# First token half's output projection, gate and norm moved beside the last inverse transforms, in a language-model tower kernel

### Which function is being tuned?

```
u = silu(x @ u_w.T + u_b);  v = silu(x @ v_w.T + v_b)      # x = layernorm(h), width D1 = 192
out = irfft(rfft(rpe) * rfft(v))[:n]                        # by matmuls with sine and cosine tables
out = (u * out) @ o_w.T + o_b
t = (x - out) @ t_w.T + t_b
h = h + silu(t / (norm(t) / sqrt(192) + 1e-8))
h = h + layernorm(h) @ weight.T + bias                      # the result
```

### Which lines change?

TensorE transposes the gated products of a unit before the next unit's last group of matmuls instead of after it (for the last unit, after its first group). The first half's output projections come before the fourth unit and its residual projection inside it. Output projections of the second half go to two banks. VectorE gates the first product before it forms the difference, and does the first half's branch sum and squares before the fourth unit's rows. The rest of the order on VectorE, ScalarE and GpSimd is new; of the four roots, the second half's first one moves from GpSimd to ScalarE and the first half's last one from ScalarE to GpSimd, so that ScalarE changes its function table three times instead of once. One copy of transposed columns moves from ScalarE to VectorE. Fillers in the tail are 10 instead of 28.

```diff
--- before.py
+++ after.py
@@ -56,6 +56,7 @@
 TOPK_OFF = float(NE)
 
 
+O3_BANKS = ((6, 6), (7, 6))
 SLICES = ((0, 4), (4, 6), (6, 8))
 E_PART = 1027
 LOW_CUTS = (1048, 1560, 2584)
@@ -522,13 +523,21 @@
                     nc.gpsimd.tensor_tensor(osp[:, NK + kt], osp[:, NK + kt], dst, ALU.add).then_inc(S("spectra1"), 1)
 
             pool.wait_ge(S("halves"), 1)
-            for a in range(2):
-                pool.wait_ge(S("t3_mean"), a + 1)
-                nc.gpsimd.tensor_tensor(st[:, 3, 8 * a:8 * a + 8], st[:, 1, 8 * a:8 * a + 8], halves[:], ALU.pow).then_inc(S("t3_root"), 1)
+            pool.wait_ge(S("t3_mean"), 1)
+            nc.gpsimd.tensor_tensor(st[:, 3, 0:8], st[:, 1, 0:8], halves[:], ALU.pow).then_inc(S("t3_root"), 1)
             rows = lambda t, a: t[:, 4 * a:4 * a + 4].rearrange("p j b c -> p j (b c)")
-            for a in range(2):
-                pool.wait_ge(S("h_new"), a + 1)
+
+            def biased(a):
+
                 nc.gpsimd.tensor_tensor(rows(x1, a), rows(h, a), spread(W("b4"), 1, 4), ALU.add).then_inc(S("h_biased"), 1)
+
+            pool.wait_ge(S("h_new"), 1)
+            pool.wait_ge(S("t3_sum"), 2)
+            biased(0)
+            pool.wait_ge(S("h_var"), 1)
+            nc.gpsimd.tensor_tensor(st[:, 3, 0:8], st[:, 2, 0:8], halves[:], ALU.pow).then_inc(S("h_std"), 1)
+            pool.wait_ge(S("h_centred"), 2)
+            biased(1)
             pool.wait_ge(S("w4_scaled"), 1)
             pool.wait_ge(S("h_biased"), 1)
             nc.gpsimd.tensor_tensor(rows(sq, 0), rows(xc, 0), rows(x1, 0), ALU.add).then_inc(S("final0"), 1)
@@ -965,13 +974,13 @@
                 n = 4 * blk + 2 * k
                 pe.wait_ge(S("yT3"), n + 2)
                 for c in range(3):
-                    ins = mm(ps[:, 6 + blk, 2 * k * P:2 * k * P + 2 * P], W("o3", c * P, (c + 1) * P), yT3[:, n:n + 2, c, :],
+                    ins = mm(ps[:, O3_BANKS[blk][k], 2 * k * P:2 * k * P + 2 * P], W("o3", c * P, (c + 1) * P), yT3[:, n:n + 2, c, :],
                              start=(c == 0), stop=(c == 2))
                 ins.then_inc(S("o3"), 1)
 
             def residual_projection(a):
 
-                pe.wait_ge(S("d3"), 2 * (a + 1))
+                pe.wait_ge(S("d3"), 4 * (a + 1))
                 for j in range(4):
                     ins = mm(ps[:, a, j * P:(j + 1) * P], tmp[:, (4 * a + j) * P:(4 * a + j + 1) * P], W("t3"))
                 ins.then_inc(S("t3"), 1)
@@ -998,20 +1007,21 @@
                     for s in range(2):
                         ins = mm(ps[:, 2 * (unit % 2) + s, 0:384], tk_s[:, s, kt, u * P:(u + 1) * P],
                                  osp[:, blk * NK + kt, s], start=(kt == 0), stop=(kt == NK - 1))
+                    if unit and kt == (NK - 2 if unit < 3 else 0):
+                        back_transposes(unit - 1)
+                    if unit == 3 and kt == 1:
+                        residual_projection(0)
                 ins.then_inc(S("inv"), 1)
-                if unit >= 1:
-                    back_transposes(unit - 1)
-            pe.wait_ge(S("uv_silu"), 2 * NT)
-            output_projection(0, 0)
-            output_projection(0, 1)
+                if unit == 2:
+                    pe.wait_ge(S("uv_silu"), 2 * NT)
+                    output_projection(0, 0)
+                    output_projection(0, 1)
+            output_projection(1, 0)
             back_transposes(NB * NU - 1)
-            output_projection(1, 0)
-            residual_projection(0)
             output_projection(1, 1)
             residual_projection(1)
-            keep_warm(24, 7)
             last_projection(0)
-            keep_warm(4, 7)
+            keep_warm(10, 7)
             last_projection(1)
 
 
@@ -1225,32 +1235,49 @@
                 dst = vs[:, V_TILES[n]] if n < NT else us[:, n - NT]
                 nc.scalar.activation(dst.rearrange("p (b c) -> p b c", b=B), ps[:, bank:bank + 2, 0:D1],
                                      ACT.Silu).then_inc(S("uv_silu"), 1)
+            part = lambda t, a: t[:, 4 * a:4 * a + 4]
+
+            def branch_square(a):
+
+                act.wait_ge(S("t3_sum"), a + 1)
+                nc.scalar.activation(part(sq, a), part(xc, a), ACT.Square).then_inc(S("t3_squared"), 1)
+
+            def branch_silu(a):
+
+                act.wait_ge(S("t3_scaled"), a + 1)
+                nc.scalar.activation(part(xc, a), part(xc, a), ACT.Silu).then_inc(S("t3_silu"), 1)
+
+            def last_square(a):
+
+                act.wait_ge(S("h_centred"), a + 1)
+                nc.scalar.activation(part(sq, a), part(xc, a), ACT.Square).then_inc(S("h_squared"), 1)
+
             for unit in range(NB * NU):
+                if unit >= 1:
+                    y_columns(2 * unit - 2)
+                    y_columns(2 * unit - 1)
+                if unit == 3:
+                    branch_square(0)
                 act.wait_ge(S("inv"), unit + 1)
                 if unit >= 1:
                     act.wait_ge(S("inv_read"), unit)
-                nc.scalar.copy(tmp[:, 0:384], ps[:, 2 * (unit % 2), 0:384]).then_inc(S("inv_even"), 1)
-                for k in range(2):
-                    if unit >= 1:
-                        y_columns(2 * (unit - 1) + k)
-            for n in range(2 * NB * NU - 2, 2 * NB * NU):
-                y_columns(n)
-            part = lambda t, a: t[:, 4 * a:4 * a + 4]
-            for a in range(2):
-                act.wait_ge(S("t3_sum"), a + 1)
-                nc.scalar.activation(part(sq, a), part(xc, a), ACT.Square).then_inc(S("t3_squared"), 1)
-            for a in range(2):
-                act.wait_ge(S("t3_scaled"), a + 1)
-                nc.scalar.activation(part(xc, a), part(xc, a), ACT.Silu).then_inc(S("t3_silu"), 1)
+                nc.scalar.copy(tmp[:, 512:896], ps[:, 2 * (unit % 2), 0:384]).then_inc(S("inv_even"), 1)
+            y_columns(2 * NB * NU - 2)
+            y_columns(2 * NB * NU - 1)
+            branch_silu(0)
             next_function(ACT.Sqrt)
-            for a in range(2):
-                act.wait_ge(S("h_centred"), a + 1)
-                nc.scalar.activation(part(sq, a), part(xc, a), ACT.Square).then_inc(S("h_squared"), 1)
-                act.wait_ge(S("T4"), a + 1)
-                nc.scalar.copy(xT[:, 512 * a:512 * a + 512], ps[:, 2 + a]).then_inc(S("xT4"), 1)
-            for a in range(2):
-                act.wait_ge(S("h_var"), a + 1)
-                nc.scalar.activation(st[:, 3, 8 * a:8 * a + 8], st[:, 2, 8 * a:8 * a + 8], ACT.Sqrt).then_inc(S("h_std"), 1)
+            last_square(0)
+            branch_square(1)
+            act.wait_ge(S("t3_mean"), 2)
+            nc.scalar.activation(st[:, 3, 8:16], st[:, 1, 8:16], ACT.Sqrt).then_inc(S("t3_root"), 1)
+            next_function(ACT.Silu)
+            branch_silu(1)
+            next_function(ACT.Sqrt)
+            last_square(1)
+            act.wait_ge(S("T4"), 2)
+            nc.scalar.copy(xT[:, 512:N], ps[:, 3]).then_inc(S("xT4"), 1)
+            act.wait_ge(S("h_var"), 2)
+            nc.scalar.activation(st[:, 3, 8:16], st[:, 2, 8:16], ACT.Sqrt).then_inc(S("h_std"), 1)
 
 
         @block.vector
@@ -1662,28 +1689,30 @@
             step(V.tensor_tensor(flat2(h), flat2(h), flat2(x1), ALU.add))
 
             dve.wait_ge(S("uv_silu"), 2 * NT)
-            for unit in range(NB * NU):
+
+            def inverse_rows(unit):
+
                 dve.wait_ge(S("inv_even"), unit + 1)
                 odd = ps[:, 1 + 2 * (unit % 2), 0:384]
                 if unit >= 1:
                     dve.wait_ge(S("yTp"), 2 * unit)
-                step(V.tensor_tensor(y3[:, 0], tmp[:, 0:384], odd, ALU.add))
-                V.tensor_tensor(y3[:, 1], tmp[:, 0:384], odd, ALU.subtract).then_inc(S("inv_read"), 1)
+                at = 4 * (unit // NU) + unit % NU
+                step(V.tensor_tensor(y3[:, 0], tmp[:, 512:896], odd, ALU.add))
+                V.tensor_tensor(y3[:, 0], y3[:, 0], us[:, at], ALU.mult).then_inc(S("y3"), 1)
+                V.tensor_tensor(y3[:, 1], tmp[:, 512:896], odd, ALU.subtract).then_inc(S("inv_read"), 1)
                 dve.wait_ge(S("inv_read"), unit + 1)
-                at = 4 * (unit // NU) + unit % NU
-                V.tensor_tensor(y3[:, 0], y3[:, 0], us[:, at], ALU.mult).then_inc(S("y3"), 1)
                 V.tensor_tensor(y3[:, 1], y3[:, 1], us[:, at + NU], ALU.mult).then_inc(S("y3"), 1)
 
-            def residual(a):
+            def residual(a, u):
 
                 lo, mid, hi = 512 * a, 512 * a + 2 * P, 512 * a + 4 * P
-                tiles = lambda v: v.rearrange("p (k t) -> p k t", t=P)
-                o3 = tiles(ps[:, 6 + a])
-                dve.wait_ge(S("o3"), 2 * (a + 1))
-                V.scalar_tensor_tensor(out=tiles(tmp[:, lo:mid][:, ::-1]), in0=tiles(xT[:, lo:mid]), scalar=W("ob"),
-                                       in1=o3[:, 1::2], op0=ALU.subtract, op1=ALU.subtract).then_inc(S("d3"), 1)
```

(49 more changed lines are left out.)

### Where does the old version spend its time?

The page is one execution under the profiler, slowest core; times in us unless marked ns, Lnnn a source line. Parts: engine busy times, 40 slices in busy tenths (PEclk is TensorE's granted clock), DMA queues, the critical chain, the costliest instruction groups (busy, mean ns, idle before and its releaser), DMA issues.

```text
span 364.6 us, 4490 instructions
## 1 busy us (share of the span) xinstructions
PE 314.7 (86%) x1632; PEld 177.5 (49%) x1644; DVE 235.8 (65%) x403; ACT 141.4 (39%) x235; POOL 108.6 (30%) x144
## 2 busy tenths in 40 slices
PE   1329878979989999989999999999989999899864
PEld 0105655633333444646864455556545556466732
DVE  1577798999989631365695455554757767753583
ACT  2013534541667677421455355553361110012240
POOL 5750100571661223100002212222002877900141
PEclk9999999999999999969699999999999999999998
DMA  7939500185000000000000000000000000000001
GB/s 254 317 91 426 233 0 0 23 138 102 1 3 2 3 3 0 2 0 2 0 1 2 0 0 3 0 0 2 1 2 0 0 2 0 0 0 0 3 0 58
DMA packets 6269, 15.23 MB, mean 42 GB/s; under 512 B 1384, under 2 KB 3816, under 8 KB 5608
## 3 DMA queue, kind: packets, MB, share of 16 engines
q1 hardware_dynamic: 5685, 14.41, 13.0%
q0 software_dynamic: 512, 0.53, 0.6%
q10 hardware_dynamic: 51, 0.01, 0.0%
HBM read 12.01 MB, written 0.52 MB: 34 GB/s over the span
## 4 chain that ended last, share of the span: by engine, by line
PE 66%; DVE 15%; POOL 7%; ACT 4%; DMA 4%; issue 3%; SPq 0%; DVEq 0%; POOLq 0%; ACTq 0%
PE ps L302 64%; DMA xc<-emb,idx_s 2%; DVE rw L1504 2%; POOL xc L393 2%; DMA arena<-arena 1%; PE ps L544 1%; DVE arena L1484 1%; POOL arena L518 1%; PE ps L959 1%; DVE xc L1308 1%; DVE st L1307 1%; DVE xc L1704 1%; POOL share L518 1%; DVE share L1474 1%; POOL share L519 1%
## 5 line engine op out<-in xcount | busy, mean ns | idle before, releaser
L1504 DVE TENSOR_REDUCE rw<-ps 128x1 f32<-128x512 f32 (+2 forms) x80 | 45.6, 627 | 5.9 <-PE ps L302 5.5
L1168 ACT ACTIVATE arena<-ps 128x1024 f32<-128x1024 f32 (+3 forms) x48 | 37.6, 812 | 28.7 <-PE ps L302 28.2
L302 PE MATMUL ps<-arena 96*128 96x512 bf16 (+7 forms) x192 | 42.9, 328 | 3.0 <-DVE rw L1504 1.9
L302 PE MATMUL ps<-bfc_s 128*128 128x512 bf16 (+2 forms) x168 | 42.9, 359 | 0.4 <-issue 0.2
L302 PE MATMUL ps<-xs,e_hi 128*128 128x512 f32 x96 | 41.3, 430 | 0.0
L1573 DVE TENSOR_TENSOR arena<-ps,arena 128x512 f32<-128x512 f32 x48 | 33.0, 691 | 11.6 <-ACT arena L1194 11.3
L302 PE MATMUL ps<-xs,e_lo 128*128 128x512 f32 x96 | 39.4, 410 | 0.0
L1194 ACT ACTIVATE arena<-ps 128x512 f32<-128x512 f32 x48 | 28.7, 598 | 26.5 <-PE ps L302 22.9
L302 PE MATMUL ps<-share,tu_s 128*128 128x384 f32 x96 | 32.5, 488 | 0.0
L302 PEld LDWEIGHTS ps<-arena 96*128 96x128 bf16 (+1 forms) x192 | 15.8, 98 | 30.4 <-DVE rw L1504 14.8
L302 PE MATMUL ps<-share,rp 128*128 128x256 f32 x14 | 8.5, 712 | 21.9 <-DVE share L1339 12.5
(11 more groups left out here) (256 smaller groups left out, 490.1 us busy)
## 6 DMA issues: line engine op xcount, KB each, us to landing
arena<-arena SPq DMA_DIRECT2D x24, 96.0 KB, 2.8
w<-wpack SPq DMA_DIRECT2D x1, 2089.0 KB, 10.5
arena<-tm SPq DMA_DIRECT2D x2, 1024.0 KB, 5.8
arena<-epack SPq DMA_DIRECT2D x1, 1540.0 KB, 11.1
arena<-rope SPq DMA_DIRECT2D x1, 1024.0 KB, 13.4
tu_s<-tu SPq DMA_DIRECT2D x2, 512.0 KB, 12.0
tk_s<-tk SPq DMA_DIRECT2D x2, 512.0 KB, 13.5
rp<-rpack SPq DMA_DIRECT2D x1, 678.5 KB, 4.0
```

Of the source, the lines that this page charges most:

```text
L302: return nc.tensor.matmul(o, l, r, start=start, stop=stop, **kw)
L1168: nc.scalar.activation(pt[:, n % PT_SLOTS, :, lo:512], ps[:, bank:bank + 2, lo:512], ACT.Exp, scale=HD ** -0.5).then_inc(S("exp_done"), 1)
L1504: V.tensor_reduce(top_view(m, part)[:, at:at + len(heads), i], src, AXX, ALU.max, negate=True).then_inc(S("ring_read"), 1)
```

### What were the times without the change?

| | before |
|---|---|
| median of 3 runs | 364.33 us |
| profiled execution, own time | 366.29 us |
| its span in the trace | 364.6 us |
| mean granted TensorE clock | 0.976 |
| PE busy | 314.7 us (86%) |
| DVE busy | 235.8 us (65%) |
| ACT busy | 141.4 us (39%) |
| POOL busy | 108.6 us (30%) |
| chain that ended last | PE 66%, DVE 15%, POOL 7%, ACT 4%, DMA 4% |

### What was predicted before the run?

TensorE bounds up to the end of the inverse transforms, then a serial chain of short passes. The passes end at 357.2, 4.8 us less than 361.96; with 0.8 given back, the forecast is 360.4 us, range 358.7 to 363.2.

### Did it help?

Faster: a run takes 1.2% less time than it did.

The kernel after took 361.72 us (median of 4 runs, 359.21 to 363.14) against 365.77 us (median of 4, 363.55 to 367.49) for the kernel before: ratio 0.9877, 95% interval 0.9836 to 0.9917, so 1.2% faster.

A forecast was written before the change was run, and what follows sets the result against it.

The forecast's parts named there:

- The fourth inverse unit would end 4.0 us later, near 339.4: Last inverse unit on TensorE: first-half projections and transposes lifted ahead of its end move that end from 335.4 to 339.4.
- The new order's passes, added up, would end at 357.2: Tail behind the last inverse unit: passes summed from 339.4 end at 357.2, which is 4.8 us less than 361.96.
- in parallel: Second half's transposes, column copies and output projection, behind 343.7 in the tail: claimed to run side by side to 344.3.
- 0.8 us given back for a falling clock: TensorE in the tail: with 18 fillers fewer, second-half projections may run at half speed; 0.8 us taken off the gain.
- The rival: Gaps before last output projections: clock drops at once, projections and transposes at half speed, table loads wait; 365.5 us; slower 0.06.

### Why was the prediction right?

It said 360.4 us and a gain of 4.0 in the tail; measured were 361.72 against 365.77 us, and 4.05 in the profiles. It started from 364.33 us for the kernel before, which with one more run had a median of 365.77; so its gain fits better than its time.

The "stretch" below runs from the first matmul of the inverse transforms to the end of the last pass: 44.87 us in the profile of the kernel before, 40.82 in that of the kernel after. Fillers are matmuls whose results nothing uses; they only keep TensorE busy. In the kernel before, 24 stand ahead of the first half's last projection and four between the two halves' last projections; the kernel after has ten, between them.

**The main cause.** Two parts, by runs. (1) 2.35 of the 4.05 us are TensorE's clock and fillers in the old tail. TensorE ran out of fillers and idled 2.46 us before the transposes for the first half's last projection; the granted clock was then 0.50 from 355 to 357 us (1.2 GHz instead of 2.4), the projection's eight matmuls took 2.07 us instead of 1.16, and four fillers at half clock, 1.44 us, stood ahead of the second half's transposes. The kernel before with 34 fillers ahead and none between took 42.52 us over the stretch instead of 44.87, with everything else old, and its clock stayed at 1.00. Taking out only the four left 44.55, since the later matmuls then ran at half clock: 0.32 us came from the four and 2.03 with the ten more ahead. In the kernel after, the clock in its profile is 1.00 through the tail. (2) The other 1.70 us (42.52 to 40.82) come from the new order: mainly the first half's branch hidden beside the fourth inverse unit, together with the second half's branch root on ScalarE; each needs the other. With the overlap but this root on GpSimd the stretch was 42.44 (an estimated 42.04 without a fall of the clock in that run); with the root moved alone in the old order it was 45.26 (43.50 likewise). In the old order the first half's scale, silu and add fill the time of GpSimd's root, so there it is not in the chain of waits. Once the first half is done early, nothing fills that time, and 1.65 us of GpSimd come onto the path; a 0.21 us root and one table load in their place start the silu 1.27 us earlier.

How part (2) divides further is open. With 34 fillers the old order still had two VectorE passes in its chain that are long beside a GpSimd add: the scaling of the second half's branch, 1.36 us against 0.69 in the kernel after, and the last pass, 0.92 against 0.69. That is 0.90 us together. The new order moved those adds, and its own such collision was worth 0.29 us. No run moved GpSimd's adds alone in the old order, so some 0.6 us of the 1.70 (an estimate, 0.90 less 0.29) may be theirs. The 1.70 us also rest on one profile of each kernel: the timed ratio of the old order with 34 fillers, 0.9908 [0.9872, 0.9943], overlaps that of the kernel after, 0.9877 [0.9836, 0.9917].

**The fourth inverse unit would end 4.0 us later, near 339.4.** Right: 339.62.

**The new order's passes, added up, would end at 357.2.** Right in order, 0.73 us short: the last pass ended at 357.93. The transposes, column copy and last output projection were set to end at 344.3 "in parallel"; they are serial behind the last gated rows (transposes at 342.41, copy at 342.99, projection 343.52 to 345.10), 0.8 us later. Slack ahead of the second half's root and silu took back half of it: silu ended at 351.37 for 351.0. The rest came behind the silu. There a 128x8 scale-and-offset on VectorE, counted at the usual 0.17, took 0.96 us beside a GpSimd add, and with that add moved to VectorE it took 0.17 again and the stretch was 0.29 us shorter. The Trainium skill ("SBUF — State Buffer", section "Who interferes with whom") says that a scale-and-offset on VectorE can take the port pair that GpSimd uses, and that of two such instructions the second to start "fully blocks". The trace agrees: GpSimd's add started at 354.71, 0.33 us ahead, and the two ended at 355.98 and 356.00.

**0.8 us given back for a falling clock.** This term failed: the granted clock of the profiled execution stayed at 1.00 through the tail. That the total came out right is luck here, since the 0.73 us by which the passes were counted short took its place.

**The largest omission: where the gain comes from.** The prediction put the whole gain down to the first half's work hidden beside the fourth unit, and named fillers only as something the change gives up. By the runs, the new order carries at most 1.70 us of 4.05. It read the half clock of the old tail as a warning for the new one, not as a cost the old one was paying. The old chain had it in one row, 3.51 us for eight matmuls and four fillers; at full clock and without them 1.16. The sum was right all the same, since it was built from the new order's passes at full clock and compared with the old end.

**The rival: the clock falls in the gaps before the last output projections, 365.5 us.** The mechanism exists: in the profile of the kernel after without fillers the last output projection took 2.58 us instead of 1.56 at exactly that place, and the clock stayed at half to the end. Its price was set too high: the stretch was then 43.88 us, still 0.99 shorter than before. The chain of waits of the kernel after has one table load, as the old one had, and most passes of the tail are not TensorE's.

### What carries over to other kernels?

A serial tail is priced first at the clock that its own rows show: eight matmuls at 2.07 us where the same eight take 1.16 elsewhere are a gain that fillers alone may fetch, so measure it before crediting a reordering with it. When a reordering makes one stream early, ask which waits that stream had been filling; here a GpSimd root that cost nothing before came onto the path, and the reorder paid only with the root moved too. And an undoing is fair only if the rest of the order is adapted to it: undoing the overlap cost 5.11 us with the new tail kept and 2.70 with the tail adapted and the root back on GpSimd, while the old order with enough fillers was only 0.08 us behind the overlap with that root on GpSimd.

### What did the runs show of the hardware?

- With the same instructions on TensorE up to there and starts equal to 0.01 us within the stretch, its clock stayed at 1.00 in the kernel after and fell to 0.50 in the same kernel without its later fillers, after gaps of about half a microsecond between short groups. The Trainium skill ("TensorE: Matmul & The Clock Gate", "What's actually happening") says that the activity measure runs freely and does not start anew with a kernel, so that the moment at which the clock rises varies. Here a fall varied; that it has the same reason, no run here shows. One profile with a full clock is no proof that a change keeps it.
- Half the clock made eight 128x128 fp32 matmuls 2.07 to 2.09 us instead of 1.16, four transposes 0.87 instead of 0.45 in the chain.
- A table load took 1.28 us in every profile; around the moved root it started within 0.03 us of the instruction before it: root to 349.33, load 349.35 to 350.63, next function 350.64. Two loads around a 0.2 us root were cheap where ScalarE waited anyway, and started the silu 1.23 us later where it did not.
- A square root of 128x8 took 1.65 us as a power on GpSimd and 0.21 us on ScalarE.
- A 128x8 pass on VectorE took 0.96 us instead of 0.17 beside a GpSimd add on 128x512, and a 128x512 pass with both inputs in SBUF 1.36 instead of 0.69.
